# A two-layer decoder on eight cores: how the first operands are loaded

## The chip, the cores and the metric

One Trainium2 chip with 8 NeuronCores. Every core runs the same program on its own tile of the output and there is no traffic between the cores. The metric is the device time in microseconds (us) of the slowest core, the median over the runs.

## What is computed

`x` is [4, 256, 512], `ctx` is [4, 64, 512]. Two layers of three blocks each, a layer norm behind every block:

```
x = layernorm(x + L0_attn(x));  x = layernorm(x + L0_xattn(x, ctx, mask));  x = layernorm(x + L0_ffn(x))
x = layernorm(x + L1_attn(x));  x = layernorm(x + L1_xattn(x, ctx));        x = layernorm(x + L1_ffn(x))
```

Only the first block matters here:

```
def L0_attn(x):                                   # 32 query heads of 16, one key/value head
    q = (x @ wq.T + bq).reshape(b, t, 32, 16)
    k = x @ wk.T + bk;  v = x @ wv.T + bv         # [b, t, 16]
    scores = einsum('bqhd,bkd->bhqk', q, k) / 4,  masked causally
    return (softmax(scores) @ v).reshape(b, t, 512) @ wo.T + bo
```

## The kernel before

Each of the eight cores owns 128 rows of one of the four sequences; a pair of cores works on the same sequence, and computes the first layers for all 256 rows of it. The program is written by hand in one block per engine (SyncE, GpSimd, ScalarE, VectorE, TensorE), and semaphores order the work. A product of two float32 matrices is made of three passes in the faster type fp32r: each operand is split into a high part (a rounded copy, by ScalarE or VectorE) and a low part (the rest, `raw - high`, by VectorE or GpSimd); `products` (L48 to L56) issues high x high, high x low, low x high.

Weights come through class `Stream`: batches of 1 MB (128 partitions x 4 chunks x 512 values) are loaded by SyncE into a ring `w_raw` of six slots, in the order of `weight_batches`. The first batch is `a0_q`, the query weights of the first attention, in four chunks; then `a0_o` (its output weights), `x0_q0`, `x0_q1`, `x0_k`, and so on. A slot is loaded again when its batch has been used. `split_high` and `split_low` make the parts of a chunk (`w_high`, `w_low`); chunks 0 and 1 of `a0_q` get their low part from VectorE, chunks 2 and 3 from GpSimd.

The first attention, `l0_self_attention`, starts as follows.

- SyncE (`load`, L375): the key and value weights (64 KB), x transposed in two halves (256 KB each, rows of 2 KB), then `w.load_first` (chunk 0 of the query weights, 256 KB), then the constants `first` (biases, scales, the identity and the causal tile, 132 KB, L380). `w.load` then sends chunk 1 (256 KB, L134), chunks 2 and 3 (512 KB, L135), and the next five batches (L137). The raw x and raw key and value weights lie in `a_pb`, a buffer that later holds the softmax.
- ScalarE (`scalar`, L453): the high parts of keys and values, `a_kvh` (L456, two), of x, `xT_high` (L459, two halves, each behind its own transfer), of chunk 0 (L160), then the causal tile `a_caus` (L462), which waits for the constants, chunk 1, and `a_kfs` from the keys.
- VectorE (`vector`, L514): the low parts `a_kvl` (L518), `xT_low` (L522, two halves) and of chunk 0 (L177), then `a_kv` (L528) out of the keys' and values' bank, chunk 1.
- GpSimd (`gpsimd`, L389): clears four buffers, then builds two selection matrices (`a_pick_h`, `a_pick_l`, L400) from the constants.
- TensorE (`tensor`, L586): 13 dummy products with `spin` (L72, 128 x 512 on a constant tile, results unused), the first half of the key and value products, 4 more dummies, the second half, then query(0), two transposes of `a_kv`, query(1), the `stack` products (L615, L616) that spread the heads, two dummies, and the first score tiles (L642, L645). The first row maximum, `a_nmax` on VectorE (L511), closes this stretch; from there on a loop over 24 score units runs.

The loop and all later blocks follow an order that is written out by hand; TensorE waits for each chunk's low part (`Stream.wait`), and SyncE's later loads wait for their slot.

## Time and profile before

| | us |
|---|---|
| median of 3 runs | 492.83 |
| lowest, highest | 492.58, 525.82 |
| the profiled execution, slowest core | 493.09 |
| its span (core 6, first to last instruction) | 491.1 |
| span of the other cores | 486.9 to 490.9 |

The profiled execution's own time is 2.0 us above its span. Work on a step of the program is read from the span; a sum is made against 493.09 and then set beside the median. The highest of the three runs was disturbed and isn't compared with.

### The profile page before, as it was taken

How to read it: one execution, taken by the hardware profiler on the slowest of the kernel's cores; microseconds unless marked ns; L12 is line 12 of the kernel's file. 1: busy time of each engine (PE TensorE's matmuls, PEld its weight loads, DVE VectorE, ACT ScalarE, POOL GpSimd, SP SyncE). 2: the span in 40 equal slices, each digit the busy share in tenths (PEclk: the TensorE clock that was granted, in tenths of full speed). 3: DMA queues.
4: the chain of work that ended last, by engine and by line, in shares of the span. 5: the costliest groups of instructions: out<-in, count | busy, mean ns of one | idle time of the engine just before them, and what ended most of it. 6: DMA issues, size and time to landing. Idle time of an engine off the chain costs nothing.

```text
span 491.1 us, 8566 instructions; the slowest of 8 cores (486.9 to 491.1 us)
## 1 busy us (share of the span) xinstructions
PE 466.6 (95%) x3020; PEld 391.3 (80%) x3020; DVE 259.4 (53%) x601; ACT 290.4 (59%) x813; POOL 312.9 (64%) x276
## 2 busy tenths in 40 slices
PE   7999999899999999799999999999889999999984
PEld 5777556677777767589999989898668999999863
DVE  3798543565455486523564545444543455455534
ACT  4797524656655761424886767767713676766730
POOL 2499716665676855260998778787920396597750
PEclk9999999999999999989999999999999999999998
DMA  7987202995443444200096423334330276550000
GB/s 182 322 247 216 87 1 63 281 331 193 161 145 141 144 176 167 85 2 1 1 276 240 154 105 116 143 97 161 141 116 1 96 262 228 189 171 2 1 0 21
DMA packets 12249, 67.14 MB, mean 137 GB/s; under 512 B 2224, under 2 KB 2736, under 8 KB 4656
## 3 DMA queue, kind: packets, MB, share of 16 engines
q1 hardware_dynamic: 12208, 66.60, 40.7%
q8 instruction: 24, 0.39, 0.3%
q14 instruction: 17, 0.14, 0.1%
HBM read 66.34 MB, written 0.26 MB: 136 GB/s over the span
## 4 chain that ended last, share of the span: by engine, by line
PE 80%; DVE 5%; ACT 4%; issue 4%; DMA 3%; POOL 2%; SPq 0%; POOLq 0%; ACTq 0%
PE bank L54 50%; PE bank L1979 6%; PE bank L887 2%; PE bank L671 2%; PE bank L879 2%; PE bank L2001 2%; PE bank L654 2%; DMA w_raw<-in_a_wq 2%; DMA w_raw<-in_x_wq 1%; ACT w_high L160 1%; PE bank L920 1%; POOL w_low L174 1%; PE bank L1689 1%; ACT a_pb L494 1%; PE bank L268 1%
## 5 line engine op out<-in xcount | busy, mean ns | idle before, releaser
L174 POOL TENSOR_TENSOR w_low<-w_raw,w_high 128x512 fp32r<-128x512 f32 x158 | 203.3, 1309 | 53.9 <-ACT w_high L160 52.2
L160 ACT ACTIVATE w_high<-w_raw 128x512 fp32r<-128x512 f32 x152 | 86.8, 630 | 5.9 <-DMA w_raw<-in_x_wq 3.1
L54 PE MATMUL bank<-xT_high,w_high 128*128 128x256 f32 (+1 forms) x176 | 50.6, 287 | 2.6 <-DVE w_low L177 2.5
L54 PE MATMUL bank<-xT_high,w_low 128*128 128x256 f32 (+1 forms) x176 | 50.0, 284 | 0.0
L54 PE MATMUL bank<-xT_low,w_high 128*128 128x256 f32 (+1 forms) x176 | 49.9, 284 | 0.0
L1525 POOL TENSOR_TENSOR a_pb<-a_pb,a_rinv 128x512 f32<-128x512 f32 (+1 forms) x32 | 25.9, 831 | 33.1 <-DVE a_rinv L1639 33.1
L54 PEld LDWEIGHTS bank<-xT_high,w_high 128*128 128x128 f32 x176 | 33.1, 188 | 3.4 <-DVE w_low L177 2.7
L1576 ACT ACTIVATE a_pb<-bank,a_nmax 128x256 f32<-128x256 f32 x64 | 26.3, 416 | 13.5 <-DVE a_nmax L1631 12.3
L54 PEld LDWEIGHTS bank<-xT_low,w_high 128*128 128x128 f32 x176 | 33.1, 188 | 0.1
L54 PEld LDWEIGHTS bank<-xT_high,w_low 128*128 128x128 f32 x176 | 33.1, 188 | 0.0
L54 PE MATMUL bank<-w_high,a_oh 128*128 128x512 f32 x72 | 30.1, 417 | 2.6 <-DVE a_ol L1651 1.7
L1979 PE MATMUL bank<-x_xT,w_raw 128*128 128x128 f32 x256 | 31.0, 275 | 0.0
L406 POOL TENSOR_TENSOR a_pb<-a_pb,a_rinv 128x512 f32<-128x512 f32 x24 | 25.5, 1076 | 8.3 <-DVE a_rinv L555 8.3
L242 POOL TENSOR_TENSOR n_rs<-n_ve,minus_half 128x1 f32<-128x1 f32 x10 | 5.5, 552 | 39.0 <-DVE n_ve L224 39.0
L1979 PEld LDWEIGHTS bank<-x_xT,w_raw 128*128 128x128 f32 x256 | 30.3, 192 | 0.0
L54 PE MATMUL bank<-w_high,xT_high 128*128 128x512 f32 (+1 forms) x72 | 30.0, 417 | 0.0
L1828 POOL TENSOR_TENSOR x_pb<-x_pb,x_rinv 128x640 f32<-128x640 f32 x16 | 20.1, 1254 | 13.9 <-DVE x_rinv L1942 13.6
L494 ACT ACTIVATE a_pb<-bank,a_nmax 128x128 f32<-128x128 f32 (+1 forms) x64 | 26.6, 450 | 3.8 <-DVE a_nmax L511 3.6
L54 PE MATMUL bank<-w_high,a_ol 128*128 128x512 f32 x72 | 28.4, 395 | 0.0
L54 PE MATMUL bank<-w_low,a_oh 128*128 128x512 f32 x72 | 28.4, 395 | 0.0
L54 PE MATMUL bank<-w_high,xT_low 128*128 128x512 f32 (+1 forms) x72 | 28.4, 394 | 0.0
L54 PE MATMUL bank<-w_low,xT_high 128*128 128x512 f32 (+1 forms) x72 | 28.3, 393 | 0.0
(295 smaller groups left out, 1287.7 us busy)
## 6 DMA issues: line engine op xcount, KB each, us to landing
w_raw<-in_x_wq SPq DMA_DIRECT2D x16, 1024.0 KB, 6.0
w_raw<-in_x_wo SPq DMA_DIRECT2D x16, 1024.0 KB, 5.8
w_raw<-in_a_wo SPq DMA_DIRECT2D x9, 1024.0 KB, 6.6
w_raw<-in_a_wq SPq DMA_DIRECT2D x8, 1024.0 KB, 7.8
w_raw<-in_x_wk SPq DMA_DIRECT2D x3, 1024.0 KB, 17.8
w_raw<-in_x_wv SPq DMA_DIRECT2D x3, 1024.0 KB, 8.2
w_raw<-in_f_w SPq DMA_DIRECT2D x2, 1024.0 KB, 5.1
w_raw<-in_a_wk SPq DMA_DIRECT2D x1, 1024.0 KB, 5.3
```

The costliest lines, as they stand in the source:

```text
L54: last = nc.tensor.matmul(out, lhsT, rhs, start=start and i == 0, stop=stop and i == len(passes) - 1, skip_group_check=cover)
L160: self.nc.scalar.activation(self.high[:, slot, c], raw, ACT.Copy).then_inc(self.m.high_act, 1)
L174: self.nc.gpsimd.tensor_tensor(self.low[:, slot, c], raw, f32(self.high[:, slot, c]), ALU.subtract).then_inc(self.m.low_pool, 1)
L406: nc.gpsimd.tensor_tensor(pv, pv, rinv[:, u % PBUF, 0:n].unsqueeze(2).to_broadcast([P, n, wd]), ALU.mult).then_inc(m.p_done, 1)
L494: last = nc.scalar.activation(pv[:, i], SB[u % 3][:, i * wd:(i + 1) * wd], ACT.Exp, bias=nmax[:, u % PBUF, i:i + 1], accum_out=rsum[:, u % ...
L654: last = nc.tensor.transpose(TB[u % 2][:, i * P:(i + 1) * P], pb[:, u % PBUF, i], k.ident[:])
L671: last = nc.tensor.matmul(OB[qt][strip * STRIP:(strip + 1) * STRIP, 0:P], vd[:, kt, odd], pt[:, u % 2, i * kts + kt], start=odd == 0 and k ...
L879: last = nc.tensor.matmul(SB[:, at:at + CTX], qT[:, h, t * P:(t + 1) * P], kT[:, u % QUARTER, u // QUARTER], start=True, stop=True)
L1525: last = nc.gpsimd.tensor_tensor(pv, pv, rinv[:, p % 2, :, q:q + 1].to_broadcast([P, 2, S - q * P]), ALU.mult)
L1576: last = nc.scalar.activation(pb[:, p % 2, j, q, q * P:], score(j, q), ACT.Exp, bias=nmax[:, p % 2, j, q:q + 1], accum_out=rsum[:, p % 2, ...
L1828: nc.gpsimd.tensor_tensor(pb[:, p % 2], pb[:, p % 2], rinv[:, p % 2].unsqueeze(2).to_broadcast([P, 2, KEYS]), ALU.mult).then_inc(m.p_done, 1)
L1979: last = nc.tensor.matmul(QB[p % 2][:, h * P:(h + 1) * P], weights[:, kt * HD:(kt + 1) * HD], xT[:, kt], start=kt == 0, stop=kt == KT - 1)
```

## The change

The loads ahead of the first products are regrouped. The key and value weights and x transposed are laid out side by side per partition on the host (`begin`, 1152 values or 4.6 KB a partition) and loaded in one transfer, with one semaphore `in_done`. The query weights are loaded as every other batch, in one transfer of 1 MB. The constants are issued by ScalarE, as its first instruction. The dummy products are 11 ahead of the key and value products, none between their halves, and 3 behind them.

```diff
@@ Stream
-            if b == 0:
-                sp.dma_start(self.raw[:, 0, 1:2], src[:, 1:2]).then_inc(self.second, 16)
-                sp.dma_start(self.raw[:, 0, 2:], src[:, 2:]).then_inc(self.arrived[0], 16)
-            else:
-                sp.dma_start(self.raw[:, b % self.RAW], src).then_inc(self.arrived[b % self.RAW], 16)
-
-    def load_first(self, sp):
-        sp.dma_start(self.raw[:, 0, 0:1], self.batches[0][1][:, 0:1]).then_inc(self.first, 16)
+            sp.dma_start(self.raw[:, b % self.RAW], src).then_inc(self.arrived[b % self.RAW], 16)
@@ split_high
-                if n < 2:
-                    engine.wait_ge((self.first, self.second)[n], 16)
-                elif n == 2 or c == 0:
+                if c == 0:
                     engine.wait_ge(self.arrived[b % self.RAW], 16 * (b // self.RAW + 1))
-                    if n > 2 and s >= self.SPLIT:
+                    if s >= self.SPLIT:
@@ l0_self_attention
-    xraw = pb[:, 0:2].rearrange("p a b n -> p (a b n)").rearrange("p (c n) -> p c n", c=KT)
-    kvraw = pb[:, 2, 0].rearrange("p (c n) -> p c n", c=KT)
+    FIRST = KT * 2 * HD0
+    begin = pb[:].rearrange("p a b n -> p (a b n)")[:, 0:FIRST + KT * S]
+    kvraw = begin[:, 0:FIRST].rearrange("p (c n) -> p c n", c=KT)
+    xraw = begin[:, FIRST:].rearrange("p (c n) -> p c n", c=KT)
@@ load
-        sp.dma_start(kvraw, a["a0_wkv"]).then_inc(m.kv_in, 16)
-        for kts, arrived in zip(halves(), x_in):
-            sp.dma_start(xraw[:, kts], a["xT"][:, kts]).then_inc(arrived, 16)
-        w.load_first(sp)
-        sp.dma_start(k.first[:], a["first"]).then_inc(m.cst, 16)
+        sp.dma_start(begin, a["begin"]).then_inc(m.in_done, 16)
@@ scalar
-        act.wait_ge(m.kv_in, 16)
+        act.dma_start(k.first[:], a["first"]).then_inc(m.cst, 16)
+        act.wait_ge(m.in_done, 16)
         for e in range(2):
             nc.scalar.activation(replicas(kvh, e), key_or_value(e), ACT.Copy).then_inc(m.kv_hi, 1)
-        for kts, arrived in zip(halves(), x_in):
-            act.wait_ge(arrived, 16)
+        for kts in halves():
             nc.scalar.activation(k.xh[:, kts, 0:S], xraw[:, kts], ACT.Copy).then_inc(m.x_hi, 1)
@@ tensor
-        spin(k, XB, 13)
+        spin(k, XB, 11)
         pe.wait_ge(m.kv_lo, 2)
         for i, kts in enumerate(halves()):
             pe.wait_ge(m.x_lo, i + 1)
             last = products(nc, SB[0][:, 0:S], ...)
-            if i == 0:
-                spin(k, XB, 4)
         last.then_inc(m.kv_made, 1)
+        spin(k, XB, 3)
```

SyncE's queue at the start of the program, before; each row is a transfer, destination first, then the shape in partitions and values:

```order
L376 DMA a_pb<-in_a_wkv 128x128
L378 DMA a_pb<-in_xT 128x512 x2
L140 DMA w_raw<-in_a_wq 128x512
L380 DMA first<-in_first 128x264
L134 DMA w_raw<-in_a_wq 128x512
L135 DMA w_raw<-in_a_wq 128x1024
L137 DMA w_raw<-in_a_wo 128x2048
L137 DMA w_raw<-in_x_wq 128x2048 x2
L137 DMA w_raw<-in_x_wk 128x2048 x2
```

The same place in the changed program:

```order
L367 DMA a_pb<-in_begin 128x1152
L132 DMA w_raw<-in_a_wq 128x2048
L132 DMA w_raw<-in_a_wo 128x2048
L132 DMA w_raw<-in_x_wq 128x2048 x2
L132 DMA w_raw<-in_x_wk 128x2048 x2
L372 DMA a_bo_b<-in_a_bo 128x512
L372 DMA acc<-in_x 128x2x512
```

Seven transfers ahead of the output weights (`in_a_wo`) have become two, and the one of the constants has left this queue.

ScalarE at the start of its program, before:

```order
L456 ACT_TABLE_LOAD
L456 ACTIVATE a_kvh<-a_pb 128x4x64 x2
L459 ACTIVATE xT_high<-a_pb 128x2x256 x2
L160 ACTIVATE w_high<-w_raw 128x512
L462 ACTIVATE a_caus<-first 128x512
L160 ACTIVATE w_high<-w_raw 128x512
L465 ACTIVATE a_kfs<-a_kv,first 64x256
```

The same place in the changed program:

```order
L441 DMA first<-in_first 128x264
L444 ACT_TABLE_LOAD
L444 ACTIVATE a_kvh<-a_pb 128x4x64 x2
L446 ACTIVATE xT_high<-a_pb 128x2x256 x2
L150 ACTIVATE w_high<-w_raw 128x512
L449 ACTIVATE a_caus<-first 128x512
L150 ACTIVATE w_high<-w_raw 128x512
L452 ACTIVATE a_kfs<-a_kv,first 64x256
```

The transfer of the constants stands ahead of the table load; the order of the copies behind it is the same.

TensorE at the start of its program, before; the rows of `a_kvh` and `a_kvl` are the key and value products, in two halves:

```order
L72 MATMUL bank<-uniform 128x512 x13
L54 MATMUL bank<-xT_high,a_kvh 128x256
L54 MATMUL bank<-xT_low,a_kvh 128x256
L54 MATMUL bank<-xT_high,a_kvl 128x256
L54 MATMUL bank<-xT_high,a_kvh 128x256
L54 MATMUL bank<-xT_low,a_kvh 128x256
L54 MATMUL bank<-xT_high,a_kvl 128x256
L72 MATMUL bank<-uniform 128x512 x4
L54 MATMUL bank<-xT_high,a_kvh 128x256
```

In the changed program, the end of the same products and what follows them:

```order
L54 MATMUL bank<-xT_high,a_kvh 128x256
L54 MATMUL bank<-xT_low,a_kvh 128x256
L54 MATMUL bank<-xT_high,a_kvl 128x256
L72 MATMUL bank<-uniform 128x512 x3
L54 MATMUL bank<-xT_high,w_high 128x256
L54 MATMUL bank<-xT_low,w_high 128x256
L54 MATMUL bank<-xT_high,w_low 128x256
```

The dummies between the halves are gone, and three stand between the key and value products and query(0), whose rows read `w_high` and `w_low`.

## Rows read from the trace of the kernel before

**Rows 1.** The page, busy time: share of the span, instructions, core 6.
```profile
PE 466.6 (95%) x3020; PEld 391.3 (80%) x3020; DVE 259.4 (53%) x601; ACT 290.4 (59%) x813; POOL 312.9 (64%) x276
```

**Rows 2.** The list of cores: span and mean granted TensorE clock.
```profile
core 1: 489.5 us, clock 0.996
...
core 3: 486.9 us, clock 0.996
...
core 6: 491.1 us, clock 0.993
```

**Rows 3.** Timeline, first row maximum of core 3, then core 1 (start, duration, us).
```profile
14.94 0.69 DVE L511 TENSOR_REDUCE a_nmax<-bank 128x4 f32<-128x512 f32 x1 [0.31 <-PE bank L645]
...
17.10 0.69 DVE L511 TENSOR_REDUCE a_nmax<-bank 128x4 f32<-128x512 f32 x1 [0.32 <-PE bank L645]
```

**Rows 4.** Chain of waits, core 6, 0 to 18 us: start, us, what.
```profile
0.74 0.37 SPq L376
...
2.10 8.01 DMA w_raw<-in_a_wq
...
10.13 0.64 ACT w_high L160
...
10.80 0.93 DVE w_low L177
...
11.77 1.69 PE bank L54 x12
...
17.11 0.70 DVE a_nmax L511
```

**Rows 5.** Stretches, core 6 then core 1: busy us, granted clock, DMA share, GB/s.
```profile
208.00:210.00 2.00, 1.79 (x4) 1.49 (x5) 1.48 (x4) 0.07 (x1) 0.87 (x2) 0.50 0.03 8
...
208.00:210.00 2.00, 2.00 (x10) 1.59 (x11) 1.24 (x3) 0.00 (x0) 1.17 (x2) 1.00 0.05 12
```

**Rows 6.** Timeline, core 6, 0 to 10 us: start, busy us, engine, line.
```profile
1.05 5.80 PE L72 MATMUL bank<-uniform 128*128 128x512 f32 x13 [1.05 <-DVE uniform L2219]
...
3.02 0.73 ACT L456 ACTIVATE a_kvh<-a_pb 128x256 fp32r<-128x256 f32 x2 [1.00 <-DMA a_pb<-in_a_wkv]
...
6.91 0.63 ACT L459 ACTIVATE xT_high<-a_pb 128x512 fp32r<-128x512 f32 x1 [1.91 <-DMA a_pb<-in_xT]
...
7.39 1.09 PE L72 MATMUL bank<-uniform 128*128 128x512 f32 x4
...
7.58 0.69 DVE L522 TENSOR_TENSOR xT_low<-a_pb,xT_high 128x512 fp32r<-128x512 f32 x1 [1.85 <-ACT xT_high L459]
...
9.01 0.28 PE L54 MATMUL bank<-xT_high,a_kvl 128*128 128x256 f32 x1
```

**Rows 7.** DMA packets, core 6: 0 to 11.3 us, 3 to 4, 6 to 8, 12 to 14.
```profile
DMA packets 985, 1.78 MB, mean 158 GB/s; under 512 B 102, under 2 KB 358, under 8 KB 970
...
DMA packets 188, 0.35 MB, mean 346 GB/s; under 512 B 19, under 2 KB 19, under 8 KB 188
...
DMA packets 97, 0.18 MB, mean 90 GB/s; under 512 B 5, under 2 KB 14, under 8 KB 97
...
DMA packets 109, 0.83 MB, mean 416 GB/s; under 512 B 7, under 2 KB 7, under 8 KB 8
```

**Rows 8.** Stretches, core 6, columns as in rows 5.
```profile
3.00:4.00 1.00, 1.00 (x4) 0.81 (x3) 0.53 (x2) 0.73 (x2) 0.00 (x0) 1.00 0.91 346
...
6.00:8.00 2.00, 2.00 (x12) 1.78 (x11) 0.42 (x1) 0.63 (x1) 0.00 (x0) 1.00 0.88 90
...
12.00:14.00 2.00, 2.00 (x19) 2.00 (x19) 1.75 (x4) 1.39 (x5) 0.00 (x0) 1.00 1.00 416
14.00:16.00 2.00, 2.00 (x19) 2.00 (x18) 0.48 (x1) 0.87 (x2) 1.29 (x1) 1.00 1.04 315
```

**Rows 9.** The page, DMA issues: KB each, us from issue to landing.
```profile
w_raw<-in_a_wk SPq DMA_DIRECT2D x1, 1024.0 KB, 5.3
```

**Rows 10.** Stretches, core 3, columns as in rows 5.
```profile
6.00:8.00 2.00, 1.49 (x10) 1.38 (x10) 0.41 (x1) 0.64 (x2) 0.00 (x0) 1.00 0.97 353
```

9 lines of the change are left out of this document (4 added, 5 removed).

## The prediction

> **What bounds the kernel now.** I read the page's head first: TensorE is busy 95% of a span of 491.1 us [rows 1], and the edit touches only the first 15 us. So the question is how long the start lasts and whether a shift of it reaches the end. The list of cores answers the second part together with the first row maximum of the first attention (the first score tile is there). Core 3 takes it at 14.94 us and ends 486.9 us after its first instruction, core 1 at 17.10 and 489.5 [rows 2, 3]: 472.0 and 472.4 us from there to the end. A core that starts 2.2 us later ends 2.6 us later, so nothing later absorbs the shift, and I carry every microsecond of the start to the end. Core 6, the slowest, has its first maximum at 17.11 [rows 4] and needs 474.0 us from there, 1.6 us more than core 1. The stretches near 208 us show why: core 6 is granted half the clock there, its lower level of 1.2 GHz, and core 1 all of it [rows 5].
>
> The chain of waits then says what makes the 17.11 us on core 6 [rows 4]: the first chunk of query weights is issued at 2.10 us and is on the chip at 10.13; ScalarE rounds it in 0.64, VectorE makes the low part in 0.93, TensorE starts query(0) at 11.77, and from there the engines run to the first maximum without a wait, 5.34 us. The key and value side is not late: its last product starts at 9.01 [rows 6], and TensorE then waits 2.5 us for weights.
>
> Why does the chunk take 8 us? By 11.30 us the core had moved 1.78 MB [rows 7], at 158 GB/s, although its DMA engines were mostly busy. From the stretches and the packet counts together I get the time of one packet: 16 engines x 2 us x 0.88 / 97 packets = 290 ns between 6 and 8 us, where all 97 are under 8 KB and 83 have 2 KB or more; 16 x 2 x 1.00 / 109 = 294 ns between 12 and 14 us, where nearly all are 8 KB [rows 7, 8]. So the slow stretch moves small packets at the pace of large ones. Against that, between 3 and 4 us the packets of x, also 2 KB, took 16 x 0.91 / 188 = 77 ns [rows 7, 8].
>
> **The change part by part.**
> 1. *x and the key and value weights in one transfer (590 KB, contiguous rows of 4.6 KB).* Issued at about 0.74 us, like the first one now. The nearest row for an undisturbed large transfer is that of the key weights of layer 1, 1 MB in 5.3 us from issue to landing [rows 9]. What follows it on the same queue I let flow at 315 GB/s, the row of 14 to 16 us [rows 8]. Ahead of this landing go 590 KB and at most the 135 KB of constants, 0.32 MB less than 1 MB (1.05 million bytes), 1.0 us less: T = 0.74 + 5.3 - 1.0 = 5.0 us. Bounds: 4.1 (416 GB/s, the row of 12 to 14 us, from about 2.0 us on) and 6.9 (the second half of x now [rows 6]).
>  The chain behind it becomes serial, as keys, values and both halves of x arrive together: two key and value copies 0.73, two copies of x at 0.63, the last low part 0.69, the second half of the products about 0.8 (from the end of that low part at 8.27 to 9.1), with gaps T + 3.6; then three dummies at 1.09 / 4 = 0.27, T + 4.4 [rows 6]. Query(0) could start at 9.4.
> 2. *All query weights as one transfer of 1 MB in rows of 8 KB.* It lands when 590 KB + 1.05 MB + 135 KB = 1.78 MB are in: W = 0.74 + 5.3 + (1.78 - 1.05) / 0.315 = 8.4 us. Bounds: 6.6 us if the whole start runs at 416 GB/s, 11.3 us if the bytes come as slowly as now (the very row that says 1.78 MB in 11.30 us [rows 7]). I take 8.4: the row it is nearest to is a large-packet transfer, and the changed start has large packets only. From landing to first maximum core 6 takes 17.11 - 10.13 = 6.98 us; 0.93 of it is the low part, which took 0.69 for the second chunk's size on an unshared port, as for x [rows 6], so I take off 0.2: first maximum at 8.4 + 6.8 = 15.2 us. The other chunks are there too: ScalarE does chunk 0, the causal tile and chunk 1 in three times 0.63, and chunk 1 is split by W + 2.7, ahead of the end of query(0) at W + 3.0.
>  So query weights (15.2), not keys (5.0 + 4.4 + 5.34 = 14.7), set the start: the gain on core 6 is 17.11 - 15.2 = 1.9 us.
> 3. *Constants on ScalarE's queue.* Its issue sits ahead of the table load, in a stretch where ScalarE only waits until 3.02 now and till T afterwards; an issue costs SyncE 0.4 us [rows 4], hidden. Cost 0; if the constants came last of all, at W, the causal tile would still be made behind chunk 0. Its 135 KB are counted in both sums.
> 4. *Two issues instead of seven ahead of the output weights.* The first reader of those is VectorE in the loop over the score units, behind the first maximum at 17.11 us [rows 4], so no gain and no loss.
> 5. *Dummies: 11 instead of 13, none between the halves, 3 behind the products.* Thirteen take 5.80 us [rows 6], eleven end at about 6.0, before the products can start at T + 2.1 = 7.1, a gap of 1.1 us; core 6 now has a gap of 2.5 us ahead of 11.77 and is granted all of the clock afterwards (stretch 12 to 14, 1.00 [rows 8]), so 0. The three behind the products end at 9.4, before query(0) at 9.9: covered by 0.5 us, and up to 0.8 us if the key side is the later one.
>
> Sum, against the profiled execution: 493.09 - 1.9 = 491.2 us (its span is 491.1, 2.0 us lie around it). The median of the runs is 0.26 lower, 492.83, so 490.9 us.
>
> The Trainium skill, "DMA: Bandwidth & Descriptors", section "Bandwidth", advises batches of at least 1 MiB for three quarters of the peak; the trace agrees in direction (416 GB/s with 8 KB packets, 90 with 2 KB). The same page, "Why a DMA increments its semaphore by 16 and not by 1", says that a transfer counts as landed only when all engines it runs on have delivered; that speaks against the merge, and is the mechanism of rival A. Its section "Issuing engines are not separate DMA queues" holds that ScalarE's queue shares the same 16 DMA engines, which would leave the bytes ahead of W as I counted them.
>
> **The rivals.**
> - *A: the first megabytes are slow whatever their shape; slower than before.* Core 3 got 353 GB/s between 6 and 8 us with the same small pieces [rows 10], and core 6 got 77 ns packets early: shape alone can't be the rule, and the start may be a matter of eight cores reading at once. Then chunk 0, instead of landing at 10.13 after its own 262 KB, waits for all four, at 11.3: first maximum 11.3 + 6.98 = 18.3, 1.2 us later, 494.0 us. It decides as soon as W is above 10.1. For it: a mean of 158 GB/s up to 11.3 us, x included [rows 7]. Against it: equal time per packet for 2 and 8 KB.
> - *B: about no change.* The start is slow by time, but less so with fewer and larger packets, W = 9.8 to 10.6; gain within 0.5 us, 492.8 us. Or x comes as late as now, T = 6.9, and the serial key side sets the start: 6.9 + 4.4 + 5.34 = 16.6, 492.3 us.
> - *C: more than forecast, the lowered clock goes too.* The stretch at half clock falls on core 6 and not on core 1, which had its first maximum at the same time to 0.01 us [rows 3 to 5], so it hangs on little, and a shift of the start may free core 6 (or hit others). That is worth 1.6 us: 490.9 - 1.6 = 489.3 us. With T = 4.1 the key side ends the start at 13.8, and with W = 6.6 nothing is later; 3.3 us in place of 1.9, 489.5 with the lowered clock and 487.9 without it.
>
> **How the numbers follow.** Forecast 50%, B 20%, A 17%, C 13%. Likeliest 490.9 us. The range goes down to 488.8 (most of C) and up to 494.2 (all of A with its 0.2 of spread). A measurement of this kernel tells about 2% from no change, 9.9 us. The whole wait for the first weights is shorter than that, and the worst landing adds a few microseconds, so faster by over 2% gets 0.01, slower 0.01, within 0.98.
>
> **What would show it.** In the profile after: one landing of the first transfer at 4 to 6 us; ScalarE's first weight copy at 8.4 (above 10.1 rival A); moved bytes between 4 and 8 us well over 200 GB/s, not 90; the first maximum at about 15.2 on the slowest cores; TensorE waiting for a low part of the weights, not for keys, ahead of query(0); and core 6's 474 us from the first maximum to the end unchanged. The forecast is wrong if the early packets stay near 290 ns for 2 KB worth of bytes, if the end doesn't follow the first maximum one to one, or if the lowered clock near 208 us moves.

## The result and the profile after

The changed kernel takes 494.89 us (median of 15 runs, 493.78 to 496.23) against 493.24 us of the kernel before on the same chip (15 runs): ratio 1.0034 [1.0021, 1.0046]. It is slower by 0.34%, about 1.7 us. Forecast were 490.9 us with a range up to 494.2; the result lies within 2% of before, but on the other side of it and outside the range. Some executions, whatever the kernel, run longer with a lower granted clock on one die (cores 0 to 3 or 4 to 7): the ratios leave them out, and so does the "die figure" of the experiments, which is the slowest core of a die, averaged over all dies of which every core has a mean granted clock of 0.985 or more.

The profiled execution took 496.09 us, 1.2 us above the median. Here are the page's span and busy time (slowest core, number 4) and the list of cores (span, mean granted TensorE clock):

```profile
span 494.1 us, 8554 instructions; the slowest of 8 cores (488.0 to 494.1 us)
...
PE 467.1 (95%) x3017; PEld 391.7 (79%) x3017; DVE 259.7 (53%) x601; ACT 290.6 (59%) x813; POOL 312.1 (63%) x276
```

```profile
core 4: 494.1 us, clock 0.990
core 5: 488.0 us, clock 0.996
...
core 7: 492.1 us, clock 0.990
```

TensorE has half a microsecond more of busy time than in [rows 1] with three matmuls less, and a lower clock. The other engines have the same work in the same time. So what changed is waiting and pace, and the cores are 6 us apart. Core 4's 494.1 us are not typical: a stretch of lowered clock far behind the start, shown below, adds 3 us to it, and the next cores end at 492.1 and 491.9. The chain of waits of core 4 (start, us, what), against [rows 4]:

```profile
0.74 6.79 DMA a_pb<-in_begin
...
7.55 0.72 ACT a_kvh L444 x2
8.28 0.53 ACT xT_high L446
...
8.83 0.70 DVE xT_low L509
...
9.67 2.90 PE bank L54 x12
12.57 0.95 PE bank L72 x3
13.52 1.44 PE bank L54 x12
...
18.60 0.70 DVE a_nmax L498
```

Two lines speak. The first transfer, x with the key and value weights, is on its way for 6.79 us and used from 7.55, where 5.0 were forecast. Then twelve products of keys and values take 2.90 us and twelve equal ones of query(0), 1 us later, 1.44 us. The first row maximum comes at 18.60 us, not 15.2. The timeline of core 4 (start, busy us, engine, line, what, in brackets the idle time ahead and what ended it) shows the same from the side of waits:

```profile
1.05 5.06 PE L72 MATMUL bank<-uniform 128*128 128x512 f32 x11 [1.05 <-DVE uniform L2205]
...
9.67 0.55 PE L54 MATMUL bank<-xT_high,a_kvh 128*128 128x256 f32 x1 [3.55 <-DVE xT_low L509]
...
11.63 0.63 ACT L150 ACTIVATE w_high<-w_raw 128x512 fp32r<-128x512 f32 x1 [2.32 <-DMA w_raw<-in_a_wq]
...
18.60 0.69 DVE L498 TENSOR_REDUCE a_nmax<-bank 128x4 f32<-128x512 f32 x1 [0.32 <-PE bank L631]
```

The eleven dummies end at 6.1 us and TensorE then stands still for 3.55 us. The stretches of core 4 (columns as in [rows 5]) show the clock behind that gap, and a second one far from it:

```profile
4.00:6.00 2.00, 2.00 (x5) 1.10 (x4) 0.00 (x0) 0.00 (x0) 0.00 (x0) 1.00 0.87 180
6.00:8.00 2.00, 0.12 (x1) 0.00 (x0) 0.00 (x0) 0.45 (x2) 0.00 (x0) 1.00 0.88 280
...
10.00:12.00 2.00, 2.00 (x11) 2.00 (x11) 0.12 (x1) 0.37 (x1) 0.74 (x2) 0.50 0.98 299
...
212.00:214.00 2.00, 2.00 (x6) 1.51 (x6) 0.51 (x1) 0.00 (x0) 1.41 (x2) 0.50 0.06 12
```

The granted clock is 0.50 from 10 to 12 us, the lower level of 1.2 GHz: most of the twelve products fall there and stand 0.21 us apart, where the later ones stand 0.12 apart. The stretch at 212 to 214 is the one that [rows 5] show in core 6 near 208 (core 2 of the kernel before is granted 0.50 there too); now core 4 alone has it. From first maximum to end core 4 needs 494.1 - 18.60 = 475.5 us, cores 0, 2 and 7 need 472.4 to 472.5, cores 1, 3, 5 and 6 from 471.6 to 471.7.

The two stretches from 4 to 8 us also hold a piece of what I forecast: 180 and 280 GB/s, where [rows 8] show 90 from 6 to 8. The bytes come faster, and the transfer lands later than its bytes need. The packets of core 4 from 0 to 5.6 us, to 7.55 (the landing), to 9.3, and to 11.63 (the landing of the query weights):

```profile
DMA packets 233, 0.69 MB, mean 122 GB/s; under 512 B 8, under 2 KB 113, under 8 KB 227
...
DMA packets 349, 1.22 MB, mean 162 GB/s; under 512 B 32, under 2 KB 160, under 8 KB 288
...
DMA packets 420, 1.77 MB, mean 190 GB/s; under 512 B 37, under 2 KB 165, under 8 KB 293
...
DMA packets 521, 2.49 MB, mean 215 GB/s; under 512 B 49, under 2 KB 177, under 8 KB 305
```

Of the 0.72 MB that stand in the queues up to the end of the first transfer (590 KB and the constants' 135 KB) 0.69 were moved at 5.6 us, but the transfer is there at 7.55, when 1.22 MB have moved. The query weights end 1.78 MB, moved by 9.3 us, but they are there at 11.63, when 2.49 MB have. In core 4 half a megabyte and more of what stands behind a transfer goes through ahead of its last piece, and it costs 2 us each time.

The cores fall into two kinds. The first transfer is used at 5.5 to 5.9 us in cores 1, 3, 5 and 6, and at 7.5 to 8.5 in cores 0, 2, 4 and 7: one of each pair (0 and 1, 2 and 3, and so on) is early and one late. The first maximum of the early ones is at 16.3 to 16.9, of the late ones at 18.5 to 19.7 us. The overtaking doesn't tell them apart. When the first transfer is used the early cores have moved 1.04 to 1.22 MB, the late ones 1.18 to 1.58, all well over the 0.72 ahead; but the early ones moved theirs at 190 to 210 GB/s from the start, the late ones at 157 to 186. Cores 3 and 5, both early, differ in one more thing, shown by their timelines:

```profile
7.58 0.55 PE L54 MATMUL bank<-xT_high,a_kvh 128*128 128x256 f32 x1 [1.46 <-DVE xT_low L509]
...
10.28 0.94 PE L72 MATMUL bank<-uniform 128*128 128x512 f32 x3
```

```profile
7.83 0.36 PE L54 MATMUL bank<-xT_high,a_kvh 128*128 128x256 f32 x1 [1.71 <-DVE xT_low L509]
...
9.59 0.63 ACT L150 ACTIVATE w_high<-w_raw 128x512 fp32r<-128x512 f32 x1 [2.12 <-DMA w_raw<-in_a_wq]
```

In core 3 (first fence) the first product takes 0.55 us and the twelve last from 7.58 to 10.28, the pace of core 4's half clock, after a gap of only 1.46 us, while its stretch reads a granted clock of 1.00:

```profile
8.00:10.00 2.00, 2.00 (x11) 2.00 (x11) 0.04 (x1) 0.25 (x1) 0.74 (x2) 1.00 0.97 299
```

In core 5 a longer gap of 1.71 us is followed by a product of 0.36 us and by full pace.

What did the pace cost, and what the landing? In core 5 TensorE waits 0.84 us for the low part of the weights ahead of query(0); in core 3 the slow products and the dummies end within 0.1 us of it. In both the first maximum comes 6.74 us after the weights' landing: 16.49 - 9.75 and 16.33 - 9.59. In the other six it comes 0.2 to 1.9 us later than that, since the slow products and dummies end after the low part is made (in core 4 at 13.52 us by the chain; the low part is ready at 13.0). With the landing W read from each core's first weight copy:

| core | first transfer | W | W + 6.74 | first maximum | of it slow pace |
|---|---|---|---|---|---|
| 0 | 7.59 | 10.82 | 17.56 | 19.43 | 1.9 |
| 2 | 7.47 | 11.06 | 17.80 | 18.53 | 0.7 |
| 4 | 7.55 | 11.63 | 18.37 | 18.60 | 0.2 |
| 7 | 8.49 | 12.55 | 19.29 | 19.66 | 0.4 |
| 5 | 5.71 | 9.59 | 16.33 | 16.33 | 0.0 |

So on the late cores the weights, 2.4 to 4.2 us after the forecast's 8.4, are the larger part, and the slow pace adds 0.2 to 1.9 us.

### The profile page after: what moved, and what is told of

Its sections match the earlier page's. It is cut to its first block, busy times and chain, and to the rows that moved or that the text cites. A ratio compares the mean times of both kernels' runs of the same rounds, so it can differ in the third digit from the quotient of the medians.

```text
span 494.1 us, 8554 instructions; the slowest of 8 cores (488.0 to 494.1 us)
## 1 busy us (share of the span) xinstructions
PE 467.1 (95%) x3017; PEld 391.7 (79%) x3017; DVE 259.7 (53%) x601; ACT 290.6 (59%) x813; POOL 312.1 (63%) x276
## 4 chain that ended last, share of the span: by engine, by line
PE 79%; DVE 7%; issue 5%; ACT 5%; DMA 3%; POOL 2%; POOLq 0%; ACTq 0%
PE bank L54 50%; PE bank L1965 6%; PE bank L873 2%; PE bank L865 2%; PE bank L1987 2%; PE bank L657 2%; PE bank L640 2%; DMA a_pb<-in_begin 1%; ACT a_pb L481 1%; PE bank L906 1%; DMA w_raw<-in_x_wq 1%; POOL w_low L164 1%; PE bank L1675 1%; ACT w_high L150 1%; PE bank L258 1%
## 5 line engine op out<-in xcount | busy, mean ns | idle before, releaser
L1562 ACT ACTIVATE a_pb<-bank,a_nmax 128x256 f32<-128x256 f32 x64 | 26.3, 416 | 13.5 <-DVE a_nmax L1617 12.3
L393 POOL TENSOR_TENSOR a_pb<-a_pb,a_rinv 128x512 f32<-128x512 f32 x24 | 25.1, 1060 | 10.1 <-DVE a_rinv L542 10.1
L1814 POOL TENSOR_TENSOR x_pb<-x_pb,x_rinv 128x640 f32<-128x640 f32 x16 | 20.1, 1254 | 13.8 <-DVE x_rinv L1928 13.6
```

Of the source, the lines that this page charges most:

```text
L393: nc.gpsimd.tensor_tensor(pv, pv, rinv[:, u % PBUF, 0:n].unsqueeze(2).to_broadcast([P, n, wd]), ALU.mult).then_inc(m.p_done, 1)
L1562: last = nc.scalar.activation(pb[:, p % 2, j, q, q * P:], score(j, q), ACT.Exp, bias=nmax[:, p % 2, j, q:q + 1], accum_out=rsum[:, p % 2, ...
L1814: nc.gpsimd.tensor_tensor(pb[:, p % 2], pb[:, p % 2], rinv[:, p % 2].unsqueeze(2).to_broadcast([P, 2, KEYS]), ALU.mult).then_inc(m.p_done, 1)
```

## The experiments

Four parts of the change can each cost something: the merged first transfer; the query weights as one transfer; the constants on ScalarE's queue; the dummies and the clock behind the gap. Where an expectation gives a theory a number, its own words say which of these it is. The kernels ran in four groups, 1 to 4, 5 to 8 and so on, each beside the kernel before on one chip and each group on another chip, so only ratios, or differences on one chip, are compared. Each experiment has its ratio to the kernel before and its die figure; experiments 5 to 8 have the die figure alone, and in 9 to 12 it rests on 5 to 12 dies only. For the kernel before it is 490.9 (experiments 1 to 4), 491.0 (5 to 8), 492.1 (9 to 12) and 490.9 us (13 to 16); for the changed kernel, from its own 15 runs, 492.2. Of an edit the lines that matter are shown; three dots stand for what is between them, and the waits and buffer views that go with a moved transfer are left out.

**1. More dummies ahead** (changed kernel):

```diff
-        spin(k, XB, 11)
+        spin(k, XB, 24)
```

> The changed kernel with 24 dummy products ahead of the key and value products instead of 11, so that TensorE is active until about 9.5 us and has no gap of 3.5 us or more on the cores that get the first transfer late. Theory 1 (the lowered clock behind that gap is what makes the changed kernel slower): granted clock 1.00 from 9 to 15 us on the late cores, the 12 key and value products in 1.5 us instead of 2.9, first maximum of the late cores at 17.6 to 18.3 us instead of 18.5 to 19.7, time 493.4 us against 494.9. Rival (the merged transfer itself is the loss, the clock costs nothing that was not covered): within 0.3 us of the changed kernel, 494.9.

Measured: 0.9994 [0.9979, 1.0009]; die figure 491.3 against 490.9. The timeline of core 2, a late core:

```profile
1.06 7.85 PE L72 MATMUL bank<-uniform 128*128 128x512 f32 x24 [1.06 <-DVE uniform L2205]
7.86 0.73 ACT L444 ACTIVATE a_kvh<-a_pb 128x256 fp32r<-128x256 f32 x2 [5.40 <-DMA a_pb<-in_begin]
9.97 0.36 PE L54 MATMUL bank<-xT_high,a_kvh 128*128 128x256 f32 x1 [1.07 <-DVE xT_low L509]
11.43 0.85 PE L72 MATMUL bank<-uniform 128*128 128x512 f32 x3
...
17.63 0.69 DVE L498 TENSOR_REDUCE a_nmax<-bank 128x4 f32<-128x512 f32 x1 [0.31 <-PE bank L631]
```

The transfer lands as late as in core 4 above, 7.86, but the gap is 1.07 us in place of 3.55, the twelve products end after 1.46 us in place of 2.90, and the first maximum is 1 us earlier, 0.7 of it because this core's weights came at 10.90 and not at 11.63. Seven of eight cores run at full pace, and in all seven the first maximum stands 6.73 to 6.75 us behind the weights, which is what the column W + 6.74 above takes full pace to give. Core 5, with a gap of 1.85 us, fell to half the clock again. By the ratios (1.0034, 0.9994, which is 492.9 us) the dummies give back 0.4%, 2 us, by the die figures (492.2, 491.3) 0.9 us; the table above has 0.2 to 1.9 for a late core. What they can't give back is the late landing: first maxima still lie at up to 19.14 us (core 1, weights at 12.39).

**2. The dummies of before** (changed kernel with 13 ahead, 4 between the halves, none behind):

```diff
-        spin(k, XB, 11)
+        spin(k, XB, 13)
...
+            if i == 0:
+                spin(k, XB, 4)
         last.then_inc(m.kv_made, 1)
-        spin(k, XB, 3)
```

> The changed kernel with the dummies as before the change: 13 ahead, 4 between the halves, none behind. Only the loads differ from the kernel before. Theory 1 (clock): the gap ahead of the products shrinks from 3.5 to about 2.6 us on late cores and fewer of them fall to half clock; 494.0 us. Rival (transfers): 494.9 or, with the four dummies between the halves now in the serial chain, up to 0.3 us more.

Measured: 1.0030 [1.0013, 1.0047], die figure 492.8. The first transfer is used at 5.1 to 7.9 us, three cores run the products at half pace and have their first maximum at 19.6 to 20.1. The 494.0 us of the clock theory did not come, the rival's 494.9 did (by the ratio, 494.7). So the changed dummies aren't what costs. Either set is too short for the new landing.

**3. The merged first transfer alone** (kernel before, with the begin transfer and nothing else changed):

```diff
-        sp.dma_start(kvraw, a["a0_wkv"]).then_inc(m.kv_in, 16)
-        for kts, arrived in zip(halves(), x_in):
-            sp.dma_start(xraw[:, kts], a["xT"][:, kts]).then_inc(arrived, 16)
+        sp.dma_start(begin, a["begin"]).then_inc(m.in_done, 16)
```

> The kernel before with one part of the change: x and the key and value weights in one transfer. Theory 2 (one landing for both makes the key side serial and late on one core of each pair): first transfer at 5.5 us on one core of each pair and at 7.5 to 8.5 on the other, key and value products 1 to 2 us later than before on the late cores, first maximum at 17.5 to 19, time 494.5. Rival (the query weights in one transfer are the loss): first weights chunk no later than before, time 493.2 as before.

Measured: 0.9947 [0.9926, 0.9967], die figure 488.9 against 490.9. The part that I had come to suspect is the one that gains. The timeline and stretches of its slowest core, number 4:

```profile
5.86 0.72 ACT L455 ACTIVATE a_kvh<-a_pb 128x256 fp32r<-128x256 f32 x2 [3.84 <-DMA a_pb<-in_begin]
7.68 0.63 ACT L160 ACTIVATE w_high<-w_raw 128x512 fp32r<-128x512 f32 x1
7.98 0.36 PE L54 MATMUL bank<-xT_high,a_kvh 128*128 128x256 f32 x1 [1.63 <-DVE xT_low L520]
...
15.73 0.69 DVE L509 TENSOR_REDUCE a_nmax<-bank 128x4 f32<-128x512 f32 x1 [0.32 <-PE bank L643]
```

```profile
4.00:6.00 2.00, 2.00 (x7) 1.48 (x6) 0.00 (x0) 0.14 (x1) 0.00 (x0) 1.00 0.96 167
6.00:8.00 2.00, 0.37 (x3) 0.05 (x1) 1.62 (x4) 1.95 (x5) 0.00 (x0) 1.00 0.87 273
```

All eight cores use the transfer between 4.5 and 5.9 us, the first chunk of query weights between 6.9 and 8.8 (7.35 to 10.24 in the kernel before), none is granted half the clock up to 17 us, and the first maxima lie at 14.9 to 16.0 us. This is the 5.0 us of the forecast, met where the query weights stay in pieces and the constants behind them on SyncE's queue. When the transfer is used these cores have moved 0.70 to 0.82 MB, against 0.59 ahead: in packets 54 to 113 beyond the transfer's own 144, each of 2 KB or so. In the changed kernel it is about as many, 39 to 105 beyond the 288 of this transfer and the constants, but they are of 8 KB, rows of the query weights. So what overtakes grows with the size of the pieces that stand behind.

**4. The query weights as one transfer, alone** (kernel before):

```diff
-            if b == 0:
-                sp.dma_start(self.raw[:, 0, 1:2], src[:, 1:2]).then_inc(self.second, 16)
-                sp.dma_start(self.raw[:, 0, 2:], src[:, 2:]).then_inc(self.arrived[0], 16)
-            else:
-                sp.dma_start(self.raw[:, b % self.RAW], src).then_inc(self.arrived[b % self.RAW], 16)
+            sp.dma_start(self.raw[:, b % self.RAW], src).then_inc(self.arrived[b % self.RAW], 16)
...
-        w.load_first(sp)
```

> The kernel before with one part of the change: all query weights in one transfer of 1 MB, behind the constants. Rival to theory 2 (the loss is that chunk 0 waits for all four): first weight copy at 10.8 to 12.5 us instead of 7.4 to 10.2, first maximum at 17.6 to 19.3, time 494.5. Theory 2: the key side stays early and the large rows make up for the wait, weights at 10 to 10.5, time 493.2, as before.

Measured: 1.0048 [1.0027, 1.0068], die figure 493.6 against 490.9: the part that costs most by itself. The timeline of core 2, then its stretch from 14 to 16 us:

```profile
6.89 0.63 ACT L448 ACTIVATE xT_high<-a_pb 128x512 fp32r<-128x512 f32 x1 [2.09 <-DMA a_pb<-in_xT]
...
11.70 0.63 ACT L150 ACTIVATE w_high<-w_raw 128x512 fp32r<-128x512 f32 x1 [4.17 <-DMA w_raw<-in_a_wq]
...
13.11 0.58 PE L54 MATMUL bank<-xT_high,w_high 128*128 128x256 f32 x1 [3.83 <-DVE w_low L167]
```

```profile
14.00:16.00 2.00, 2.00 (x11) 2.00 (x11) 1.06 (x3) 0.25 (x2) 0.00 (x0) 0.50 0.94 324
```

x comes as before (6.91 in [rows 6]), the weights at 10.8 to 11.9 us in all cores, TensorE waits 2.0 to 3.8 us, and every core is granted 0.50 of the clock from some point between 11.9 and 15 us, ahead of query(0) or in it. The first maximum then comes 8.1 to 9.3 us behind the weights in place of 6.74. Core 2 has its first maximum at 21.0. By 11.7 us it had moved 2.43 MB, while the weights end 1.78: the overtaking is there without the merged transfer and without a second queue.

**5. The merged transfer and the constants on ScalarE's queue** (experiment 3 and one moved line):

```diff
-        sp.dma_start(k.first[:], a["first"]).then_inc(m.cst, 16)
...
     def scalar(act):
+        act.dma_start(k.first[:], a["first"]).then_inc(m.cst, 16)
```

> Two parts of the change: x with the key and value weights in one transfer, and the constants from ScalarE's queue; query weights in three pieces and dummies as before. Theory 3 (the loss of the changed kernel comes from the query weights in one transfer alone, which also delays the first transfer on one core of each pair): first transfer at 4.5 to 6 us on all cores, as with the first transfer alone, time within 0.5 us of that kernel, 2.2 to 2.8 us below the kernel before. Rival (the constants on a second queue share the engines with the first transfer and delay it): first transfer at 5.5 to 7.5 us, time 1 to 2 us above that.

Measured, by the die figure alone: 491.7 against 491.0. With the constants there, the gain of experiment 3 is gone. Of cores 4 to 7, cores 4 and 6 use the first transfer at 5.06 and 5.57 us, cores 7 and 5 at 6.39 and 7.03. Core 5 then has a gap of 2.64 us, its products and the dummies between them run from 9.14 to past 12.99, most of it at half pace, and its first maximum comes at 18.47.

**6. The merged transfer and the query weights as one** (experiments 3 and 4 together, constants on SyncE's queue, dummies of before):

> The first transfer merged and the query weights in one transfer, constants on SyncE's queue behind the first transfer, dummies as before. Theory 3: first transfer at 5.5 us on one core of each pair and 7.5 to 8.5 on the other, first weight copy at 9.4 to 12.5, time 1 to 2 us above the kernel before. Rival (constants on ScalarE's queue make the first transfer late): first transfer at 4.5 to 6 us on all cores.

Measured, die figure: 492.3 against 491.0. Transfers used at 4.5 to 5.3 and 6.0 to 6.3 us, weights at 9.8 to 11.35. So the loss is there with the constants back in SyncE's queue as well.

**7. The merged transfer and packed query weights** (experiment 3; the host lays each chunk of the weights out in one piece, so that the pieces of 2 KB follow each other instead of lying 8 KB apart, and the program's view of them is rearranged to match; chunks 2 and 3, which had pieces of 4 KB, now have 2 KB too):

```diff
-    a["a0_wq"] = np.ascontiguousarray(wq).reshape(P, NCH, D)
+    a["a0_wq"] = np.ascontiguousarray(wq.reshape(P, NCH, D).transpose(1, 0, 2))
```

> The first transfer merged, query weights in three transfers as before, but laid out on the host so that each chunk is contiguous: rows of 2 KB without the 6 KB between them; chunks 2 and 3 then come in 2 KB rows as well. Theory 4 (the 2 KB pieces are slow because of the 8 KB between their starts): 4 to 8 us at 200 GB/s and more instead of 45 to 170, first weight copy at 5.5 to 7 us, first maximum 14.3 to 15.6, time 0.3 to 1 us below the kernel with the first transfer merged alone. Rival (small packets at the start are slow whatever the layout): rates of 45 to 170 GB/s stay, time unchanged.

Measured, die figure: 490.7 against 491.0; of a pair, the core that ends first takes 486.9, the other 489.9. The stretches of core 4 (early):

```profile
4.00:6.00 2.00, 2.00 (x7) 1.52 (x6) 0.85 (x3) 1.38 (x4) 0.00 (x0) 1.00 0.98 208
6.00:8.00 2.00, 1.65 (x11) 1.20 (x10) 1.80 (x3) 1.32 (x3) 0.37 (x1) 1.00 0.93 240
```

Over all cores 180 to 226 GB/s from 4 to 6 us and 207 to 276 from 6 to 8, where experiment 3, on another chip, has 45 to 167 and 111 to 322. Experiments 15 and 16 repeat it on one chip: 45 to 192 and 79 to 329 with the pieces apart, 160 to 288 and 203 to 295 with them together. With pieces of the same 2 KB the rate is higher and more even once they lie together, so the distance in HBM, not the size alone, made the slow packets of the forecast. The expected time did not come: 0.3 us below the kernel before, where the merged transfer alone was 2.0 below it. The split of the pairs is larger (4.45 to 5.2 and 6.1 to 6.9 us), and core 6 met the gap: its first maximum was at 19.42.

**8. The query weights wait for the first transfer** (changed kernel):

```diff
         sp.dma_start(begin, a["begin"]).then_inc(m.in_done, 16)
+        sp.wait_ge(m.in_done, 16)
```

> The changed kernel with one wait more: SyncE issues the query weights only when the first transfer has landed. Theory 3 (the megabyte behind it, of the core itself or of its neighbour, takes the bandwidth of the first transfer): first transfer at 4 to 5.5 us on all cores, no split into early and late cores. Then the weights need about 5.3 us from issue, so first weight copy at 9.5 to 11, first maximum at 16.3 to 17.8, time about 493.5. Rival (the first transfer is late by itself or by the constants): 5.5 on one core of each pair and 7.5 to 8.5 on the other stay, weights at 13, time 496 and more.

Measured, die figure: 494.8 against 491.0. The packets of core 6 from 0 to 6.25 us, the landing, then its timeline:

```profile
DMA packets 288, 0.73 MB, mean 116 GB/s; under 512 B 32, under 2 KB 160, under 8 KB 288
```

```profile
6.25 0.72 ACT L445 ACTIVATE a_kvh<-a_pb 128x256 fp32r<-128x256 f32 x2 [3.80 <-DMA a_pb<-in_begin]
...
12.75 0.63 ACT L150 ACTIVATE w_high<-w_raw 128x512 fp32r<-128x512 f32 x1 [4.73 <-DMA w_raw<-in_a_wq]
```

Nothing is in the queue behind it, so exactly its own bytes and the constants' have moved, 0.73 MB in each of the eight cores, and no core gets it after 6.25 us, where the changed kernel's late ones have 7.5 to 8.5. This shows that the load behind the first transfer delays it, by 1.2 us and more on the late cores. As all eight cores wait here, it doesn't show how much of that is the core's own queue and how much its neighbours' traffic; it is the 1.22 MB of core 4 that show bytes of its own queue going ahead. The wait costs more than it brings: the weights come at 12.3 to 13.05 us on five cores, and neither forecast of the time, 493.5 or 496 and more, describes a die figure 3.8 us above that of the kernel before.

**9. The constants on ScalarE's queue alone** (kernel before with the moved line of experiment 5):

> The kernel before with one part of the change: the constants issued by ScalarE. Theory 5 (on a second queue they interleave with the first transfers instead of coming behind them, and delay them): key and value weights land at 3.3 to 4 us instead of 2.6 to 3.5, the later half of x at 6.5 to 8.5 instead of 4.8 to 7.5, slowest core of an undisturbed die 0.5 to 1 us later than that of the kernel before (491.0). Rival (a queue of its own only matters beside the merged transfer, and gets the constants early): the die's slowest core at 490.5 to 491.0.

Measured: 0.9993 [0.9963, 1.0022], die figure 492.5 against 492.1. By itself the move costs nothing that these runs can tell, though the interval leaves room for 1.1 us. The traces have the later landings of theory 5: the key and value weights at 3.2 to 3.9 us, where the kernel before has 2.6 to 3.5. Cores 2 and 6 fell to half the clock behind a wait of about 2 us for weights and had their first maximum at 18.14 and 20.42.

**10. Experiment 5 with 20 dummies ahead:**

```diff
-        spin(k, XB, 13)
+        spin(k, XB, 20)
```

> First transfer merged, constants on ScalarE's queue, and 20 dummies ahead of the first products instead of 13, so that TensorE has no gap there. Of the 2.8 us that the constants cost beside the merged transfer (slowest core of an undisturbed die 491.7 against 488.9), theory 6 puts most on the lowered clock behind the gap: landings stay at 5.1 to 5.6 and 6.4 to 7.0 us, no stretch below full clock, late cores' first maximum 16.0 to 16.8 instead of 17.9 to 18.5, slowest core of a die 489.8. Rival (the late landing alone costs it): 491.4 or more, as the added dummies gain nothing.

Measured: 0.9980 [0.9954, 1.0006], die figure 492.7 against 492.1. No core is granted a lowered clock at the start, yet half of them still use the transfer at 6.6 to 8.8 us and have the first maximum at up to 18.6. The ratio leans to a gain and the die figure to a loss; neither is more than the spread. The 489.8 us of theory 6 did not come: with the clock taken out of the question this kernel stands 0.6 us above the kernel before, and experiment 5, with the gap, 0.7. The late landing alone is enough to keep it there; the landings were later here than in experiment 5 as well, so what the clock cost in that one is not settled.

**11. Experiment 7 with 18 dummies ahead and none between:**

```diff
-        spin(k, XB, 13)
+        spin(k, XB, 18)
...
-            if i == 0:
-                spin(k, XB, 4)
```

> A candidate: first transfer merged, constants on SyncE's queue, query weights in three transfers with contiguous chunks, 18 dummies ahead, none between the halves, none behind. If late landing on one core of each pair (6.1 to 6.9 us) plus the lowered clock ate what the contiguous chunks gain, then without the gap: query(0) from 8.2 (early) and 9.8 to 10.4 (late), first maximum 13.6 and 15.2 to 15.8, slowest core of a die 488.0. Rival (landing spread alone): 489.5 to 490.7.

Measured: 0.9956 [0.9923, 0.9989], die figure 490.1 against 492.1, 2.0 below; first maxima 13.9 to 15.65 us, about as expected. Two things gain here over experiment 7. Without dummies between the halves the first maximum of the late cores comes 8.9 us behind their first transfer and not 9.9, and no core has a lowered clock up to 17 us.

**12. Experiment 3 with 15 dummies ahead and none between:**

> A candidate: the kernel before with the first transfer merged, 15 dummies ahead and none between the halves. The key side is 1.1 us shorter, the weights as with the first transfer alone (6.9 to 8.8, second chunk 8.3 to 10.9): cores whose query(0) waits for keys gain up to 1.1 us, the others nothing, slowest core of a die 488.4 to 488.9 against 488.9. Rival: the gap ahead of query(0) lowers the clock, 489.5 or more.

Measured: 0.9985 [0.9963, 1.0007], die figure 490.8 (an average of five) against 492.1. Inconclusive beside experiment 3: first maxima 13.8 to 16.7 us, no better than with the dummies between the halves.

**13. The changed kernel with the query weights in three pieces again:**

```diff
-            sp.dma_start(self.raw[:, b % self.RAW], src).then_inc(self.arrived[b % self.RAW], 16)
+            if b == 0:
+                sp.dma_start(self.raw[:, 0, 1:2], src[:, 1:2]).then_inc(self.second, 16)
+                sp.dma_start(self.raw[:, 0, 2:], src[:, 2:]).then_inc(self.arrived[0], 16)
+            else:
+                sp.dma_start(self.raw[:, b % self.RAW], src).then_inc(self.arrived[b % self.RAW], 16)
...
         sp.dma_start(begin, a["begin"]).then_inc(m.in_done, 16)
+        w.load_first(sp)
```

> The changed kernel with the query weights in three pieces again. Theory 7 (two terms make the loss: the query weights in one transfer, and the constants beside the merged first transfer): the first transfer at 5.1 to 5.7 and 6.4 to 7.0 us, first weight copy 7.8 to 10, time 493.0 to 493.8, between the changed kernel (494.9) and the kernel with only the first transfer merged (491.4). Rival (the whole loss is the query weights): 491.4.

Measured: 1.0024 [1.0004, 1.0045], die figure 491.6 against 490.9. The weights are back at 8.2 to 9.7 us, and the loss is 0.7 us by the die figure in place of the change's 1.3, 1.2 by the ratio in place of 1.7. About half of it or more stays, and the forecast 493.0 to 493.8 us is missed (494.4 by the ratio). The timeline of core 2:

```profile
6.90 0.72 ACT L455 ACTIVATE a_kvh<-a_pb 128x256 fp32r<-128x256 f32 x2 [4.45 <-DMA a_pb<-in_begin]
...
9.01 0.55 PE L54 MATMUL bank<-xT_high,a_kvh 128*128 128x256 f32 x1 [2.89 <-DVE xT_low L520]
...
18.65 0.69 DVE L509 TENSOR_REDUCE a_nmax<-bank 128x4 f32<-128x512 f32 x1 [0.32 <-PE bank L642]
```

The transfer at 6.90 us, a gap of 2.89, a first product of 0.55 us, which is half pace, and the same 18.6 as core 4 of the changed kernel, with weights that were there 3 us sooner. Four of eight cores have their products at half pace. Core 1, at full pace, has its first maximum 9.49 us behind the first transfer, core 2 11.75: the pace costs 2.3 us there.

**14. The changed kernel with the constants on SyncE's queue again**, behind the first transfer and ahead of the query weights:

```diff
         sp.dma_start(begin, a["begin"]).then_inc(m.in_done, 16)
+        sp.dma_start(k.first[:], a["first"]).then_inc(m.cst, 16)
...
-        act.dma_start(k.first[:], a["first"]).then_inc(m.cst, 16)
```

> The changed kernel with the constants on SyncE's queue again, behind the first transfer. Theory 7: the first transfer at 4.5 to 5.3 us on one core of each pair and 6.0 to 6.3 on the other, first weight copy at 9.8 to 11.4 as before, time 493.8 to 494.4. Rival (constants cost only with the weights in pieces): 494.9.

Measured: 1.0041 [1.0023, 1.0058], die figure 492.5 against 490.9. The late cores' transfer improves to 5.5 to 6.4 us, and the weights still come at 9.95 to 11.7. In core 0 they are used at 11.71, with TensorE waiting 3.17 us ahead of query(0) and its first product taking 0.58 us. It is slower than either forecast, 495.3 us by the ratio. The loss only changes sides.

**15. Experiment 3 again, beside these:**

> The kernel before with the first transfer merged and nothing else, beside the three others on one chip, as their base. If its gain is real: 1.5 to 3 us below the kernel before, first transfer 4.5 to 5.9 us on all cores. If it was an accident of six runs: within 0.7 us of the kernel before.

Measured: 0.9967 [0.9945, 0.9990], die figure 489.5 against 490.9; first transfer used at 4.3 to 6.0 us. Two cores with 5.98 and 5.77 had gaps of 2 us and half pace this time (first maxima 17.4 and 17.2), the others 14.6 to 16.0.

**16. Experiment 11 again:**

> The candidate with contiguous chunks, 18 dummies ahead and none between the halves, beside its base. Expected 0.3 to 1 us below the kernel with the first transfer merged, 2.5 to 3.5 us below the kernel before, no stretch below full clock ahead of the first maximum. If the spread of landings within a pair eats the gain: 0 to 1 us above the base.

Measured: 0.9948 [0.9927, 0.9969], die figure 488.3 against 490.9, the lowest of all. The timeline of core 1, the latest core:

```profile
1.06 6.67 PE L72 MATMUL bank<-uniform 128*128 128x512 f32 x18 [1.06 <-DVE uniform L2215]
6.66 0.72 ACT L455 ACTIVATE a_kvh<-a_pb 128x256 fp32r<-128x256 f32 x2 [4.64 <-DMA a_pb<-in_begin]
8.33 0.62 ACT L160 ACTIVATE w_high<-w_raw 128x512 fp32r<-128x512 f32 x1
8.78 0.35 PE L54 MATMUL bank<-xT_high,a_kvh 128*128 128x256 f32 x1 [1.06 <-DVE xT_low L520]
...
15.60 0.69 DVE L509 TENSOR_REDUCE a_nmax<-bank 128x4 f32<-128x512 f32 x1 [0.32 <-PE bank L641]
```

The transfer is nearly as late as in experiment 13, 6.66 against 6.90, but 18 dummies leave a gap of 1.06 us in place of 2.89, and the first maximum is 3 us earlier, about 2.3 of it pace by the two cores of experiment 13. Its die figure is 1.2 us below that of experiment 15 on the same chip; the ratios' intervals overlap. That is the version to keep: one merged first transfer, query weights in pieces that lie together, constants behind them on SyncE's queue, 18 dummies ahead.

The parts side by side, die figure minus that of the kernel before on the same chip (the spread of one die is about 1 us, so differences of 0.5 us are not read; for the change itself the comparison is with another chip's 490.9):

| merged first | weights as one | constants on ScalarE's queue | dummies | us | experiment |
|---|---|---|---|---|---|
| yes | | | before | -2.0, -1.4 | 3, 15 |
| | yes | | before | +2.7 | 4 |
| | | yes | before | +0.4 | 9 |
| yes | | yes | before | +0.7 | 5 |
| yes | yes | | before | +1.3 | 6 |
| yes | yes | yes | before | +1.9 | 2 |
| yes | | yes | changed | +0.7 | 13 |
| yes | yes | | changed | +1.6 | 14 |
| yes | yes | yes | changed | +1.3 | the change |
| yes | yes | yes | 24 ahead | +0.4 | 1 |

The parts don't add up. Beside the merged transfer the constants cost over 2 us (from -1.7 to +0.7) and alone 0.4; the weights as one cost 3 us beside it and 2.7 alone; both together, with the same dummies, cost 3.6 and not 5.4. The likely reason, argued and not shown by a run of its own, is that each makes a core get its operands late behind a gap of TensorE, with half pace behind the gap, and that such a wait is paid once.

## Why the prediction was wrong, by its steps

**The step that failed: "It lands when 590 KB + 1.05 MB + 135 KB = 1.78 MB are in".** The sum counted the bytes ahead of a transfer in its queue and took the landing to be when so many had moved. In core 4, 1.78 MB had moved at 9.3 us, but the weights landed at 11.63 with 2.49 MB moved. Of the 3.2 us by which 8.4 was short, 0.9 are the rate and 2.3 what went through from behind. The same step gave T = 5.0: in core 4, 0.69 of 0.72 MB had moved at 5.6 us, and the landing was at 7.55 with 1.22. Experiment 8 shows it as a cause for the first transfer: with nothing behind it, it lands when its 0.73 MB are in, at 6.25 us at the latest. The kernel before had the same in small. Its first chunk of query weights ends 0.85 MB of the queue, which core 6 had moved by 8.3 us, but it was used at 10.13, when this much had moved:

```profile
DMA packets 833, 1.28 MB, mean 126 GB/s; under 512 B 86, under 2 KB 337, under 8 KB 831
```

This row could have been read ahead of the forecast; I set the 10.13 us down to the rate alone. The cut into 262, 262 and 524 KB was what kept the first chunk early: 7.35 to 10.24 in the kernel before, against 10.8 to 11.9 in experiment 4, which changes nothing else.

**"Eleven end at about 6.0, ... so 0".** The dummies ended at 6.1 us, as said. The gap behind them was 1.1 us only by the forecast's T; it was 3.55 us in core 4, and it did cost: the granted clock fell to 0.50 and the twelve products took 2.90 us in place of 1.44. I had argued from core 6 of the kernel before, which has a gap of 2.5 us and stays at full clock [rows 8]. That was one core, and its gap stood behind the products, not ahead of them. What reaches the first maximum of it is 0 to 1.9 us by the table of cores, and 0.9 us (die figure) to 2 us (ratio) by experiment 1. Where the weights are not late it is all paid: core 2 of experiment 13 has its first maximum at T + 11.75, where the forecast's key side has T + 9.74 and core 1 beside it T + 9.49.

**"Constants on ScalarE's queue. Cost 0".** Not contradicted in the kernel before (experiment 9), wrong beside the merged transfer: the late core of a pair then gets it at 6.2 to 7.0 us (experiments 5 and 13) and not at 6.0 or before (experiments 3 and 15), with a gap of 1.7 to 3.5 us. I had counted the 135 KB as bytes ahead, but at 315 GB/s, which makes 0.4 us. On one chip, experiments 13 and 15, the early cores' landing moved by 0.7 us and the late ones' by 0.9. At the 135 to 157 GB/s at which the cores of experiment 15 had moved their bytes up to that landing, 135 KB are 0.9 to 1.0 us, an estimate.

**The order of the two sides** held where the pace was full: in core 5 TensorE waits for the low part of the weights, as said, and W + 6.74 stands beside the forecast's W + 6.8. At full pace the weights would have set the start in the late cores too (core 4: T + 9.74 = 17.3 against W + 6.74 = 18.4). With the slow products the key side came last in six cores, by little in most: in core 4 at T + 11.05 = 18.60.

**What held.** The end follows the first maximum almost one to one: 471.6 to 472.6 us lie between them in six of eight cores before and in seven after. Within that the late cores need 0.8 us more than the early ones (472.4 against 471.6), which no experiment here explains. The lowered clock far behind the start did move, from cores 2 and 6 to core 4, and cost 3 us there; as rival C said, it hangs on little. From 6 to 8 us the rate rose from 90 GB/s [rows 8] to 280. The packet time for 2 KB pieces that I took to be one of all small packets belongs to pieces that lie 8 KB apart (experiments 7, 15 and 16). Two lower bounds of the forecast, 4.1 and 6.6 us, don't follow from 416 GB/s from 2.0 us on, which gives 3.7 and 6.3; nothing hung on them.

**The rivals.** Rival A came nearest, by its consequence and not by its premise: the chunk waits for all four, W is above 10.1 in the four late cores, 494.0 forecast and 494.9 measured. But A had the first megabytes stay as slow as before, and they did not: core 4 had moved its 1.78 MB by 9.3 us and not by 11.3. That its W of 11.3 lies beside the 11.63 of core 4 is luck. I gave it 17% and argued against it with the time of a packet; that argument was about rates, and the rates did rise. The sentence that stood for it, from the Trainium skill, "DMA: Bandwidth & Descriptors", section "Why a DMA increments its semaphore by 16 and not by 1", bears on what the runs show: a transfer counts as landed when the last of its engines has delivered, and 2.49 MB had moved where 1.78 were asked for. The advice of the Trainium skill, on the same page in "Bandwidth", to batch to at least 1 MiB goes with a higher rate here (280 GB/s in core 4 from 6 to 8 us against 90 in core 6 before), and the change lost time all the same, since the reader needed the first quarter only.

**What stays open.** Why one core of a pair moves its first bytes more slowly than the other. Which one it is changes from run to run (core 6 early after the change, 7 in experiment 3), and nothing in the trace of one core says which it will be. Whether the pace falls behind a gap is not settled by the gap alone: 1.71 us kept full pace in core 5 and 1.46 did not in core 3.

## What to carry to other kernels

Keep the first operand that an engine waits for in a transfer of its own, no larger than what is needed first, and expect some of what is queued behind it to land first: here 0.1 to 0.2 MB where pieces of 2 KB stood behind, and 0.3 to 1.0 MB where rows of 8 KB did. Merge only what is needed at the same moment. Measure each part of such a change alone and beside the others, since here a gain of 1.4 to 2.0 us, a loss of 2.7 and something near zero made a loss of 1.3. When a landing moves, lengthen the dummy work to reach to it: the late landing brought a second cost, slow matmuls behind the gap, of up to 2 us on a core. That gives back the second cost and never the landing itself (experiments 1 and 10).
